# Deformable sampling: contracting eight tiles at once, products over pairs of banks, sums one tile later

## The diff under test

Steps go round the four images: a round is one step of each, with 8 tiles. VALT holds the samples of a round. One contraction per round has the weights as stationary operand and 256 pixels as moving operand; each image goes to its own 32 partitions of one bank, so YACC is already laid out by channel. VectorE multiplies two banks in one call. The sums are split 4 to 2: four banks are half-summed by GpSimd and reduced by VectorE one tile later; the other two are reduced in the tile. VectorE makes hat chunks 2 and 3 (of 9, negated, with two blocks of weights negated to match). A tile's transposes of the tile before stand behind its products. Bias, ReLU and residual of three quarters of the result are made ahead of the last contraction; block 1's result is in RES, and a copy of it to X is made in block 2.

```diff
-GROUPS = ((0, 1), (2, 3), (4, 5), (6, 7, 8))
+GROUPS = ((0, 1), (2, 3), (4, 5, 6), (7, 8))
+DVE_GROUP = 1
+SPLIT = 4
+ROUNDS = STEPS // B
+RCOLS = STEP * PT
+EARLY = (ROUNDS - 1) * RCOLS
...
+        PRODA = [later(n_ft0, n_first), scratch[:, 0:n_first]]
+        PRODC = scratch[:, n_first:HALVES * K * BANK_COLS]
-        VALT = sb("VALT", [CHUNK, NCHUNK * PT])
+        VALT = sb("VALT", [CHUNK, B, NCHUNK, RCOLS])
-        YACC = sb("YACC", [P, TILES_B * (B + 1) * C])
+        YACC = sb("YACC", [P, (ROUNDS + 1) * RCOLS])
... (GpSimd)
-                    prod = PROD[:, 0, :].rearrange("p (m w) -> p m w", w=w)
+                    prod = PRODA[t].rearrange("p (m w) -> p m w", w=w)
                     nc.gpsimd.tensor_tensor(prod[:, :, 0:w // 2], prod[:, :, 0:w // 2], prod[:, :, w // 2:w],
... (ScalarE, a step)
                             absolute(1 - u, nfill, used, (0, 1))
                             row_absolute(nfill)
                             column_hat(1 - u, nfill, GROUPS[0])
-                            values(event0 + step * STEP)
                             absolute(1 - u, nfill, used, (2, 3))
                             row_hat(nfill)
-                            absolute(1 - u, nfill, used, (4,))
-                            column_hat(1 - u, nfill, GROUPS[1])
-                            absolute(1 - u, nfill, used, (5, 6))
+                            values(event0 + step * STEP, (b - 1) % B, 1)
+                            absolute(1 - u, nfill, used, (4, 5, 6))
                             column_hat(1 - u, nfill, GROUPS[2])
-                            values(event0 + step * STEP + 1)
                             absolute(1 - u, nfill, used, (7, 8))
                             column_hat(1 - u, nfill, GROUPS[3])
+                            if b == 0:
+                                act.wait_ge(S0["w_ready"], round0 + i + (SEED + 1))
+                            values(event0 + step * STEP + 1, b, 0)
... (VectorE)
+                def dve_hats(parity, fill):
+                    ...
+                    nc.vector.tensor_scalar(hat, hat, 1.0, 1.0, ALU.min, ALU.subtract).then_inc(s["hat_last"], 1)
+                def sum_first(t, count):
+                    dve.wait_ge(s["half_sum"], count)
+                    nc.vector.tensor_reduce(VAL[:, t, 0:SPLIT * K * 16],
+                                            PRODA[t].rearrange("p (m w) -> p m w", w=w)[:, :, 0:w // 2],
+                                            AX.X, ALU.add).then_inc(s["val_ready"], 1)
+                def tile_step(parity, t, n0, event, vals, tiles, fill, result):
+                    for k in range(0, HALVES * K, 2):
+                        dve.wait_ge(s["val_ready"], vals + (SEED - 1 if k == 0 else SEED))
+                        dve.wait_ge(s["z_ready"], SEED + n0 + k + 2)
+                        ...
+                        nc.vector.tensor_tensor(
+                            prod.rearrange("p (k m r w) -> p k m r w", k=2, m=nb, w=w),
+                            PBZ[:, bank:bank + 2, 0:BANK_COLS].rearrange("p k (m r w) -> p k m r w", m=nb, w=w),
+                            ...
+                            ALU.mult).then_inc(s["z_free"], 2)
+                        if k == 0:
+                            sum_first(1 - t, tiles)
+                        if k == 2 and t == 1:
+                            dve_hats(1 - parity, fill + 1)
+                        if k == 2 and t == 0 and result is not None:
+                            add_result(*result)
+                    dve.wait_ge(s["z_free"], n0 + HALVES * K + 4)
+                    dve.wait_ge(s["t_ready"], SEED + event)
+                    nc.vector.tensor_reduce(VAL[:, t, SPLIT * K * 16:], PRODC.rearrange("p (m w) -> p m w", w=w),
+                                            AX.X, ALU.add).then_inc(s["val_ready"], 1)
... (TensorE)
-                def contract(event, wpar):
+                def contract(event, turn):
                     for q in range(NCHUNK):
-                        ins = nc.tensor.matmul(W_BANK[:, wpar * C:(wpar + 1) * C], VALT[:, q * PT:(q + 1) * PT],
-                                               wt[:, q, :], start=(q == 0), stop=(q == NCHUNK - 1))
+                        for b in range(B):
+                            ins = nc.tensor.matmul(W_BANK[b * C:(b + 1) * C, 0:RCOLS], wt[:, q, :], VALT[:, b, q, :],
+                                                   start=(q == 0), stop=(q == NCHUNK - 1))
                                     for k in range(HALVES * K):
...
                                         products(u, t, b, rows, n0, (k,))
-                                        if k == K - 1:
-                                            transposes(event, val00 + tile * 2, 1 - t)
-                                    contract(event, t)
+                                        if k == K - 1 and b == 0 and t == 1:
+                                            contract(event0 + (step * STEP), round0 + i)
+                                    transposes(event, val00 + tile * 2, 1 - t)
... (TensorE, after the loop)
-                for j in range(2):
-                    for k in range(TILES_B // 2):
-                        ins = nc.tensor.transpose(D_BANK[j][:, k * PT:(k + 1) * PT],
-                                                  YACC[:, first * C:(first + B) * C], IDENT[:, :])
-                keep_warm(3, T_BANK)
```

More of the change, by code:

```diff
@@ L66 @@
 PLAN = ((0, 1, None, 2, 3, None), (4, 5, 6, 7, 8, None))
-GROUPS = ((0, 1), (2, 3), (4, 5), (6, 7, 8))
-NEEDS = [1 + [c in g for g in GROUPS].index(True) for c in ((k * K + K - 1) * SPX // 512 for k in range(HALVES * K))]
+GROUPS = ((0, 1), (2, 3), (4, 5, 6), (7, 8))
+ACT_GROUPS = len(GROUPS) - 1
+DVE_GROUP = 1
+assert NCHUNK * CHUNK == 288 and CHUNK == 96 and SPX == 256 and PT == 128 and GROUPS[DVE_GROUP] == (2, 3)
+SPLIT = 4
+ROUNDS = STEPS // B
+RCOLS = STEP * PT
+assert TILES_B == ROUNDS * STEP
+EARLY = (ROUNDS - 1) * RCOLS
+HAT_ORDER = [0, None, 1, 2]
+NEEDS = [HAT_ORDER[[c in g for g in GROUPS].index(True)] for c in ((k * K + K - 1) * SPX // 512 for k in range(HALVES * K))]
+assert NEEDS == [0, None, 1, 1, 2, 2]
 R_REACH = 1
@@ L224, in build @@
         TMASK = sb("TMASK", [P, 1])
-        PB = [ctx.enter_context(nc.psum_tensor(f"PB{n}", [P, 512], f32)) for n in range(8)]
+        PBD = [ctx.enter_context(nc.psum_tensor(f"PB{n}", [P, 512], f32)) for n in range(2)]
+        PBZ = ctx.enter_context(nc.psum_tensor("PBZ", [P, 4, 512], f32))
+        PBT = [ctx.enter_context(nc.psum_tensor(f"PB{n}", [P, 512], f32)) for n in range(6, 8)]
+        PB = PBD + [PBZ[:, n, :] for n in range(4)] + PBT
         D_BANK, Z_BANK, T_BANK, W_BANK = PB[0:2], PB[2:6], PB[6], PB[7]
@@ L545, in row_hat, with values @@
                                      ).then_inc(S0["row_hat"], part.stop - part.start)
-            def values(event):
+            def values(event, b, t):
                 act.wait_ge(S0["t_ready"], SEED + event + 1)
-                act.wait_ge(S0["w_ready"], SEED + event)
-                nc.scalar.copy(VALT[:, :], T_BANK[0:CHUNK, 0:NCHUNK * PT]).then_inc(S0["vt_done"], 1)
+                nc.scalar.copy(VALT[:, b, :, t * PT:(t + 1) * PT],
+                               T_BANK[0:CHUNK, 0:NCHUNK * PT].rearrange("p (q m) -> p q m", q=NCHUNK)
+                               ).then_inc(S0["vt_done"], 1)
             def sample():
@@ L569, in sample @@
                     row_hat(fill0, slice(1, 2))
[L570 to L574, removed]
+                    with act.Fori(0, ROUNDS) as i:
+                        for b in range(B):
+                            u = b % 2
+                            step = B * i + b
                             nfill = act.snap(fill0 + step + 1)
@@ L596, in sample @@
                         if k == 1:
[L597 removed]
+                            values(event0 + TILES, B - 1, 1)
             act.wait_ge(ld_fs, 16)
@@ L650, in _ @@
                 transposed_offsets(q)
+            act.wait_ge(ld_w0, 128)
             sample()
-            act.wait_ge(ld_w0, 128)
-            for j in range(2):
-                act.wait_ge(s["res_mm"], j + 1)
-                nc.scalar.activation(RES[:, j * 512:(j + 1) * 512], D_BANK[j][:, :], ACT.Relu,
-                                     bias=BIAS[:, 0:1]).then_inc(s["x_done"], 1)
+            act.wait_ge(s["y_zero"], 2)
+            nc.scalar.activation(RES[:, EARLY:HW], YACC[:, RCOLS + EARLY:], ACT.Relu, bias=BIAS[:, 0:1]).then_inc(s["x_done"], 1)
             def row_layer(s, n, bias, modulated):
@@ L679, in weighted_row @@
                                    Z_BANK[y % 4][:, 0:R_TERMS]).then_inc(s["fc_act"], 1)
-                shifted_copies(n, X)
+                shifted_copies(n, X if n == 3 else RES)
+                if n == 1:
+                    nc.scalar.copy(X[:, :], RES[:, :]).then_inc(x_kept, 1)
                 offsets(0)
@@ L809, in sample @@
                 nb = K * GH
```

(134 more changed lines are left out.)

44 lines of the change are left out of this document (29 added, 15 removed).

## The program it belongs to

```python
x = x + _L0_conv_ref(_gn(x), ...)      # block 1
x = x + _L1_conv_ref(_gn(x), ...)
x = x + _L2_conv_ref(_gn(x), ...)
x = x + _L3_conv_ref(_gn(x), ...)

# _L0_conv_ref, its end
val = _bilinear(fg, py, px) * mask[:, :, :, None]           # samples [B,G,9,4,H,W]
wr = dcn_w.reshape(G, CG, CG, K * K)
out = jnp.einsum('bgtchw,goct->bgohw', val, wr) + dcn_b.reshape(1, G, CG, 1, 1)
feat_align = jax.nn.relu(out.reshape(B_, OUT_NC, H_, W_))
return feat_align + feat_arm
```

## Where the time went without the edit

| | us |
|---|---|
| median of 3 runs (513.7 to 515.16) | 515.04 |
| profiled execution, own time | 514.86 |
| its span in the trace | 513.1 |
| TensorE matmul busy in the span | 467.1 (91%) |
| VectorE busy | 433.9 (85%) |
| ScalarE busy | 411.2 (80%) |
| GpSimd busy | 278.0 (54%) |
| one step of block 1 (two tiles), from a contraction's start at 151.93 to that of the second after it at 165.70 | 13.77 |
| block 1's loop, last product matmul | ends near 276 |

### One profiled run, no edit

How to read it: one execution, slowest core, us unless ns; L and a number is a source line. 1 busy time by engine, 2 the same in 40 slices (tenths; PEclk the granted TensorE clock), 3 DMA queues, 4 the chain that set the end, 5 groups by cost and what they waited for, 6 DMA issues and landing times.

```text
span 513.1 us, 11688 instructions
## 1 busy us (share of the span) xinstructions
PE 467.1 (91%) x3441; PEld 408.8 (80%) x3441; DVE 433.9 (85%) x719; ACT 411.2 (80%) x549; POOL 278.0 (54%) x191
## 2 busy tenths in 40 slices
PE   1897899999999999999999898999995599999994
PEld 0694799999999999999997346999991236899993
DVE  4898579988988998989897874898999887589897
ACT  5486899999999999999999797877765188787771
POOL 6244566666666566665667200588880000278884
PEclk9899899999999999999999999999997889999998
DMA  5500000000000000000000000000000000000001
GB/s 141 122 6 1 1 2 2 0 0 0 0 0 0 0 0 0 0 0 0 0 0 0 0 1 0 2 0 0 0 1 1 0 2 1 1 0 0 1 0 42
DMA packets 3504, 4.17 MB, mean 8 GB/s; under 512 B 1769, under 2 KB 2732, under 8 KB 3482
## 3 DMA queue, kind: packets, MB, share of 16 engines
q1 hardware_dynamic: 2956, 3.41, 2.5%
q10 hardware_dynamic: 528, 0.52, 0.3%
HBM read 2.36 MB, written 0.52 MB: 6 GB/s over the span
## 4 chain that ended last, share of the span: by engine, by line
PE 78%; DVE 11%; ACT 5%; issue 4%; POOL 1%; DMA 1%; DVEq 0%; ACTq 0%; POOLq 0%
PE PB L1233 30%; PE PB L1347 24%; PE PB L1217 6%; PE PB L1329 4%; PE PB L1248 4%; PE PB L1240 3%; DVE XR L773 3%; PE PB L1313 2%; PE PB L1173 2%; PE PB L1412 1%; PE PB L1184 1%; ACT HAT L671 1%; DVE BST L750 1%; DVE HAT L906 1%; DMA X<-in_x 1%
## 5 line engine op out<-in xcount | busy, mean ns | idle before, releaser
L1233 PE MATMUL PB<-ARENA,HAT 128*128 x1152 | 181.5, 300 | 0.3 <-issue 0.3
L1233 PEld LDWEIGHTS PB<-ARENA,HAT 128*128 128x128 f32 x1152 | 161.4, 190 | 3.1 <-issue 0.9
L826 DVE TENSOR_TENSOR PROD<-PB,ROWH 128x480 f32<-128x480 f32 x192 | 117.9, 653 | 22.6 <-PE PB L1233 19.5
L1347 PEld LDWEIGHTS PB<-ARENA,HAT 128*128 128x128 f32 x1152 | 128.8, 192 | 3.3 <-issue 3.3
L1347 PE MATMUL PB<-ARENA,HAT 128*128 x1152 | 129.1, 275 | 2.4 <-ACT ARENA L678 2.4
L671 ACT ACTIVATE HAT<-ROWH,PCONST 32x1152 f32<-32x1152 f32 x72 | 90.2, 1253 | 11.0 <-PE PB L1347 10.1
L524 ACT ACTIVATE HAT<-PB 128x512 f32<-128x512 f32 x153 | 85.5, 597 | 12.0 <-PE PB L1217 11.4
L400 POOL TENSOR_TENSOR PROD<-PROD 128x720 f32<-128x720 f32 x32 | 53.8, 1681 | 59.4 <-DVE PROD L826 59.4
L532 ACT ACTIVATE HAT<-HAT,PCONST 128x1024 f32<-128x1024 f32 x66 | 82.9, 1256 | 0.5
L838 DVE TENSOR_REDUCE VAL<-PROD 128x144 f32<-128x1440 f32 x64 | 78.8, 1273 | 4.8 <-DVE PROD L826 1.5
L1217 PE MATMUL PB<-ARENA,SELB 110*128 (+1 forms) x306 | 59.0, 274 | 3.7 <-ACT HAT L524 2.7
(11 more groups left out here) (156 smaller groups left out, 616.6 us busy)
## 6 DMA issues: line engine op xcount, KB each, us to landing
X<-in_x SPq DMA_DIRECT2D x1, 512.0 KB, 3.9
ARENA<-PROD SPq DMA_DIRECT2D x4, 128.0 KB, 2.8
out<-RES SPq DMA_DIRECT2D x1, 512.0 KB, 2.6
ROWD<-in_selb SPq DMA_DIRECT2D x1, 495.0 KB
TOGEN<-in_togen SPq DMA_DIRECT2D x1, 288.0 KB
WR<-in_wr SPq DMA_DIRECT2D x2, 144.0 KB, 2.4
ARENA<-RES ACTq DMA_DIRECT2D x2, 128.0 KB, 3.1
ARENA<-RES SPq DMA_DIRECT2D x2, 128.0 KB, 3.6
```

Of the source, the lines that this page charges most:

```text
L826: ins = nc.vector.tensor_tensor(prod.rearrange("p (m r w) -> p m r w", m=nb, w=w), z.rearrange("p (m r w) -> p m r w", m=nb, w=w), rowh.un ...
L1233: ins = nc.tensor.matmul(o, lhs, rhs, start=True, stop=True)
L1347: ins = nc.tensor.matmul(Z_BANK[j * 2 + k][:, (t - a) * R_COLS:(t - a + 1) * R_COLS].rearrange("p (y o) -> p y o", y=R_WIN), HATR[:, parit ...
```

## Measured

The edit cost 4.3% of the run time.

The changed kernel takes 536.66 us (median of 4 runs, 535.99 to 537.96) against 514.57 us before: a ratio of 1.0433, 95% interval 1.0416 to 1.045. It is 22 us slower where 13 us less were forecast. The profiled execution has a span of 535.3 us.

A forecast was written before the change was run, and what follows sets the result against it. The prediction took TensorE to bound block 1's loop. It summed 515.0 - 12.5 (TensorE's gain in the loop) - 2 (end of block 1) + 1 (given back) to about 501.5 us, between 494 and 512.

The forecast's parts named there:

- What leaves TensorE's queue shortens the loop: Block 1's loop: TensorE shows 0.0 us idle before its products; 33 contractions of 0.59 us hold its queue, 19.5 us in all.
- The price of the new contraction: TensorE in block 1: 24 instructions of 256 columns take about 1.4 us; five cost 7 us, so TensorE gains about 12.5 us.
- VectorE's step of about 12.1 us: Block 1's loop: from 7.8 us of products and 4.9 of reductions, fewer calls and an added 0.7 us hat give about 12.1 us.
- GpSimd's half sums grow by a third but have slack: Block 1's loop: GpSimd's half sums become a third longer, but its slack was expected to leave TensorE the limit.
- TensorE stays the limit at about 12.9 us a step: Block 1's loop: a step falls from 13.77 to about 12.9 us, set by TensorE, with VectorE 0.8 us behind.
- The end of block 1, 2 us less: End of block 1: eight transposes with 1.09 us go, three quarters of activation and residual add move ahead: about 2 us.
- The rival: Block 1's loop: too little buffer in bank pairs holds TensorE about 1.2 us a step, 19 us, 520 us; chance of slower 0.11.

## Afterwards

### Why the prediction was wrong

The forecast was 501.5 us; the kernel took 536.66. The main cause is the order of GpSimd's instructions. Its half sum grew by a third, starts one bank later, and stands ahead of the next step's row distances (ROWD, from which the row hats are made). ScalarE waits in order for the row distances, TensorE for the banks that ScalarE empties behind them, VectorE for TensorE's products, and the half sum for VectorE's. This ring takes 14.64 us a step, and 16.2 in every fourth, which has a contraction: 14.98 on average, against 13.77 before, where TensorE set the step. With the row distances alone moved ahead of that half sum the kernel took 519.17 us. With the order kept and the half sum made over half of its rows, it fell from 2.56 to 1.56 us, a step lost the same 1.00 us, and the kernel took 522.45 us.

Point by point:

- **"What leaves TensorE's queue shortens the loop."** Wrong as a rule for the kernel before. With two thirds of its contraction left out that kernel took 512.81 us against 513.78, 1 us less and not 13: a wait of TensorE's transposes for VectorE's reductions stood right behind, about 0.03 us a tile (1 us over 32 tiles). An idle time of 0.0 before the products says who is ahead, not by how much. The changed kernel has no such wait in its loop, so this step alone would not have spoiled the forecast.
- **The price of the new contraction.** Forecast 1.4 us, measured 1.50 us for 24 instructions. Right.
- **VectorE's step of about 12.1 us.** Calls add up to 6 x 1.155 + 4 x 1.15 + 0.68 + 0.10 = 12.3 us. Right as work, though the 7.8 us of products before that it started from counts times that overlap (12 x 652 ns; the busy time of the row is 115.2 us for 188, so 7.35 us a step). And the hat's 0.68 us holds only where no GpSimd call has begun: it took 2.69 us beside GpSimd's row distances in the kernel that has only these moved. When the hat was moved as well, a step fell from 13.87 to 12.82 us on average, and the kernel from 519.17 to 503.53 us.
- **"GpSimd's half sums grow by a third but have slack."** This step failed, and it decided the sign. The share of time that an engine idles (54% busy before) is no slack where its instructions stand in order between two waits. The half sum grew from 1.68 to 2.56 us, of which some 0.4 us is its turn behind VectorE's hat (the other half sum of the step took 2.16), and ScalarE's wait for the row distances behind it grew from 0.4 to 2.56 us a step. In this ring 1.00 us of half sum is 1.00 us of the step, as the run over half of its rows showed.
- **"TensorE stays the limit at about 12.9 us a step."** It was not so in the changed kernel, where TensorE was busy 89% of the time from 80 to 280 us. It is so once the row distances and the hat are both moved: TensorE is then busy without a gap from 80 to 240 us, a step takes 12.82 us on average (12.55, or 13.63 with a contraction), and from its first product to its last the loop takes 208.6 us against 222.8 before, 14.2 us less where 12.5 were forecast. The kernel took 503.53 us, a ratio of 0.9797 to before. The gain was there; the order of two instructions hid it.
- **The end of block 1, 2 us less.** It became 0.5 us longer up to the convolution: the statistics of block 2's norm came 9.4 us behind the last product where they took 10.1, but the convolution then waited 1.81 us for its normalised input where it had waited 0.60.
- **The start was not in the sum.** VectorE's copy of the identity took 5.01 us instead of 3.32 beside GpSimd's zero fills, which have 2.71 us for VALT in them now, and the first hats of VectorE, which are also wider, took 5.26 us instead of 1.42. With the fills moved alone the changed kernel took 531.48 us, 5.2 less.
- **The rival** (hat or half sum holds TensorE about 1.2 us a step, 520 us) named GpSimd's longer half sum and VectorE's hat, but laid the wait to too little buffer in the bank pairs. The half sum acted through ScalarE's wait for the row distances instead, the hat only once that was mended. The step came out 2.1 us over 12.9 on average, not 1.2, and a chance of 0.11 for a slower kernel was too low.

The lock that the Trainium skill describes ("SBUF — State Buffer", "Who interferes with whom") would have priced the hat: what is left of a GpSimd call that has begun is added to it. With the row distances alone moved, 2.15 us of that call were left when the hat began, and the hat took 2.01 us longer than 0.68.

### What to carry to other kernels

Where four engines wait for one another in a loop (here 67 to 89% busy), sum the longest ring of waits before summing busy times: follow one in-order queue from the instruction that grows to the next one behind it, to who waits for that, until you are back, and compare the result with the period. A cheap test before a large change is to leave out part of the work that it shortens: if the time stays, a second limit is right behind. When work moves to VectorE from SBUF to SBUF, look at what GpSimd does in that moment, and put it where GpSimd waits.

### What the runs showed of the hardware

- One and the same hat of 1,024 fp32 columns on VectorE took 0.68 us where it began 0.16 us ahead of a GpSimd call and 2.69 us where it began inside one of 2.68 us, all of it shown as busy and none as waiting. Pair products out of PSUM took 1.15 us either way.
- 24 contraction instructions of 256 fp32 columns onto four column blocks took 1.50 us.
- A late start of the column transposes also cost clock: over them the granted clock was 0.56, mostly the lower level of 1.2 GHz, where TensorE had waited 3.71 us for VectorE, and 1.00, 2.4 GHz, in the kernel with the fills moved, where other matmuls ran until just ahead of them. They took 6.42 and 4.01 us.
